# TensorE's loops written out in both stages, with some loads and GpSimd steps put elsewhere

**Profiler page.** One profiled execution on the slowest core, in us unless ns is written; L12 is line 12 of the kernel. 1 busy time (PEld: TensorE's weight loads), 2 busy tenths in 40 slices (PEclk: granted clock), 3 DMA queues, 4 the chain that ended last, 5 costly groups with the idle time before them and its releaser, 6 DMA issues. The chain is left out here.

```text
span 3265.6 us, 39428 instructions
## 1 busy us (share of the span) xinstructions
PE 3116.2 (95%) x14899; PEld 1704.5 (52%) x14899; DVE 2064.6 (63%) x2799; ACT 1113.9 (34%) x1760; POOL 1687.6 (52%) x759
## 2 busy tenths in 40 slices
PE   5999999999999999999849999999999999999999
PEld 3556566565555665665524444444444444444444
DVE  4898998899989999999943344334344334334312
ACT  4665665656556665555311011101001011011100
POOL 5788898898878988988532122112112212212210
PEclk8999999999999999999969999999999999999999
DMA  5334434334344454343156313232332322322110
GB/s 210 135 113 149 152 125 160 132 143 161 126 161 155 145 168 150 112 142 126 65 196 226 126 66 115 88 104 88 104 105 77 113 85 100 107 84 101 71 52 26
DMA packets 145638, 397.02 MB, mean 122 GB/s; under 512 B 12272, under 2 KB 28784, under 8 KB 129904
## 3 DMA queue, kind: packets, MB, share of 16 engines
q1 hardware_dynamic: 145456, 394.43, 34.7%
HBM read 308.15 MB, written 86.25 MB: 121 GB/s over the span
## 5 line engine op out<-in xcount | busy, mean ns | idle before, releaser
L1315 PE MATMUL ps<-w_hi,h_hi 128*128 128x512 f16 x2048 | 780.8, 381 | 21.5 <-issue 18.0
L1317 PE MATMUL ps<-w_hi,h_lo 128*128 128x512 f16 x2048 | 780.3, 381 | 0.0
L1316 PE MATMUL ps<-w_lo,h_hi 128*128 128x512 f16 x2048 | 780.3, 381 | 0.0
L1201 POOL TENSOR_TENSOR xt<-xt,vl 128x2048 f32<-128x2048 f32 x32 | 144.1, 4504 | 1021.2 <-DMA xt<-x_scratch 756.9
L811 PE MATMUL ps<-op,it 128*128 128x512 f32 x1024 | 447.3, 595 | 12.8 <-DVE op L957 12.8
L1427 DVE SCALAR_TENSOR_TENSOR xt<-ps,w_back,xt 128x512 f32<-128x512 f32 x128 | 95.8, 749 | 388.5 <-PE ps L1317 387.4
L736 PE MATMUL ps<-wt,fp 128*128 128x512 f16 x1536 | 338.2, 380 | 1.4 <-DVE wt L924 1.4
L1315 PEld LDWEIGHTS ps<-w_hi,h_hi 128*128 128x128 f16 x2048 | 201.4, 98 | 260.4 <-issue 30.3
L1317 PEld LDWEIGHTS ps<-w_hi,h_lo 128*128 128x128 f16 x2048 | 201.2, 98 | 244.3 <-issue 4.6
L811 PEld LDWEIGHTS ps<-op,it 128*128 128x128 f32 x1024 | 195.2, 191 | 247.4 <-issue 230.4
L1316 PEld LDWEIGHTS ps<-w_lo,h_hi 128*128 128x128 f16 x2048 | 201.3, 98 | 230.0 <-issue 4.6
(11 more groups left out here) (176 smaller groups left out, 5828.3 us busy)
## 6 DMA issues: line engine op xcount, KB each, us to landing
sg<-lora_ab SPq DMA_DIRECT2D x112, 512.0 KB, 4.3
cg<-ctx SPq DMA_DIRECT2D x32, 1024.0 KB, 5.2
xv<-x SPq DMA_DIRECT2D x32, 1024.0 KB, 5.2
x_scratch<-xv SPq DMA_DIRECT2D x32, 1024.0 KB, 5.6
xt<-x_scratch SPq DMA_DIRECT2D x32, 1024.0 KB, 4.9
out<-xt SPq DMA_DIRECT2D x32, 1024.0 KB, 3.9
xg<-x SPq DMA_DIRECT2D x30, 1024.0 KB, 8.7
xrow<-x SPq DMA_DIRECT2D x24, 1024.0 KB, 6.3
```

The source lines that it names most:

```text
L1201: nc.gpsimd.tensor_tensor(xt[:, k, :], xt[:, k, :], vl[:, :], ALU.add).then_inc(vl_ok, 1)
L1315: nc.tensor.matmul(ps[:, c, :], h_hi[:, k, i, :], w_hi[:, i, cols], start=(i == 0), stop=False)
L1316: nc.tensor.matmul(ps[:, c, :], h_hi[:, k, i, :], w_lo[:, i, cols], start=False, stop=False)
L1317: last = nc.tensor.matmul(ps[:, c, :], h_lo[:, k, i, :], w_hi[:, i, cols], start=False, stop=(i == KT - 1))
```

**Old kernel.**

| | us |
|---|---|
| timed runs (3) | 3266.36, 3270.66, 3274.55; median 3270.66 |
| profiled execution | 3267.37 |
| its span, first to last instruction | 3265.6 |
| TensorE busy | 3116.2 |
| VectorE busy | 2064.6 |
| GpSimd busy | 1687.6 |
| ScalarE busy | 1113.9 |
| mean granted TensorE clock | 0.982 |

**Task.**

```python
x = x + autocorrelation(layernorm(x), ctx, ctx)     # 8 heads
x = x + ffn(layernorm(x), gate, kernel, bias, lora_A, lora_B, lora_A_shared, lora_B_shared)
```

**Modification.** SP queue: in a step of b = 0 to 3 the adapter block (and its gate) is issued behind the weight row `xrow` and no longer as the first thing. The mask `nyq` is loaded behind the first table and counts on that table's semaphore `s_ft`; ScalarE waits for both at its start and no longer for all tables, TensorE for the three other tables.

GpSimd, start of the kernel: `subtract_row(0, 1)` stands behind `rest_of_q(0, 0)`, so `first_rows(0)` (the power that gives the row scales) comes earlier; `corr_sums(0, 0)` stands ahead of `rest_of_u(0, 1)`.

TensorE: all three loops are Python loops, so the steps are written out in the program, with constants in their waits and addresses. The other engines keep their loops.

```diff
                     def step(b, g, more, lead, far, last, rows, convert):
                         n = GPB * b + g
-                        if not convert:
-                            load_adapter(b, g)
                         if far:
                             load_row(*ahead(b, g, 3))
                             load_query(*ahead(b, g, 3))
                         if not convert:
                             sp.wait_ge(row_used, n + 1)
                             sp.dma_start(xrow[:, :], w_t[n]).then_inc(s_wx, 16)
+                            load_adapter(b, g)
...
                     sp.dma_start(ft[:, :, :, :], fwd_tab).then_inc(s_ft, 16)
+                    sp.dma_start(nyq[:, :], nyq_mask).then_inc(s_ft, 16)
...
                     sp.dma_start(fp[:, :, :, :, :], fwd_pair).then_inc(s_tabs, 16)
-                    sp.dma_start(nyq[:, :], nyq_mask).then_inc(s_tabs, 16)
...
                     subtract_row(0, 0)
                     rest_of_u(0, 0)
-                    subtract_row(0, 1)
                     first_rows(0)
                     fold_q(0, 0)
                     rest_of_q(0, 0)
+                    subtract_row(0, 1)
                     fold_q(0, 1)
+                    corr_sums(0, 0)
                     rest_of_u(0, 1)
-                    corr_sums(0, 0)
                     first_rows(1)
...
-                    act.wait_ge(s_ft, 16)
+                    act.wait_ge(s_ft, 32)
...
                     high_of_u(0, 0)
-                    act.wait_ge(s_tabs, 64)
                     store_spectrum(0, 0, 1)
...
-                    pe.wait_ge(s_tabs, 64)
+                    pe.wait_ge(s_tabs, 48)
                     q_spectrum(0, 0)
...
-                    with pe.Fori(1, B // 2) as b:
+                    for b in range(1, B // 2):
                         for g in range(GPB):
                             step(b, g, True, True)
                     for g in range(GPB):
                         step(B // 2, g, True, True, g == 0)
-                    with pe.Fori(B // 2 + 1, B - 1) as b:
+                    for b in range(B // 2 + 1, B - 1):
                         for g in range(GPB):
                             step(b, g, True, True)
...
-                    with pe.Fori(1, B - 1) as b:
+                    for b in range(1, B - 1):
                         for t in range(TT):
                             step(b, t, True, True)
```

**After the run.** Run time went down by 1.2%.

The changed kernel takes 3232.21 us (median of 4 timed runs, 3230.89 to 3233.4) against 3270.62 us before (4 runs). The ratio is 0.9883, 95% interval [0.9866, 0.99]. The forecast was 3228, with 3216 to 3245 as its range. The kernel before, run again beside the experiments, had medians of 3265.87 to 3269.43 us, so the 38 us between the two medians above are at the high end; the profiled executions differ by 34.1. The profiled execution took 3233.24 us, its span 3231.4, mean clock 0.985.

The account below looks back on a forecast made before the run. TensorE, busy 3116.2 of 3265.6 us, was taken as the bound. Terms 27.4 + 0 + 5.0 + 8.4 = 40.8 us gave 3226.6 from the profiled execution, 3229.9 from the timed median; forecast 3228, range 3216 to 3245.

Parts of the forecast that it names:

- (a): Middle attention steps don't speed up, VectorE bounds them already; adapter move gives 3 us or less; 3233 us; chance 0.14.
- (b): Multiplication stage: store, reload, add and statistics chain at each iteration's first step replaces the back-edge wait; 3235.5 us; chance 0.12.
- What bounds the kernel: Whole kernel: TensorE busy 3116.2 of 3265.6 us; reachable waits are 18.0 us "issue", 11.0 us `eo`, and the start.
- Part 1: TensorE's multiplication loop written out: five back-edge periods become like straight ones, 27.4 us less, lower bound 20.
- what else is late at those places: Lower bound at multiplication back edges: adapter sums' slack falls from 6.17 to 0.5 us; up to 7.5 us given back.
- Part 2: TensorE's attention loops written out: worth 0, jumps hidden behind 32 queued fp32 matmuls; bounds 0 to 16 us.
- (c): Attention loops' jumps cost more than seen, removal pays 3 x 3.7 to 5.5 us; 3212 to 3217 us; chance 0.04.
- Part 3: Kernel start: earlier mask and moved GpSimd work start the first normalisation 5.0 us earlier; bounds 3.5 and 5.5.
- Part 4: Attention steps, b = 0 to 3: adapter block later brings the query earlier, removing most `eo` waits; 8.4 us, bounds 3 and 17.
- (d): Multiplication stage's five gaps come with other engines' back edges, which stay; 13.4 us remain, 3255 us; chance 0.05.
- (e): Written-out stages: straight code starves TensorE, late pieces cost 5.5 us each; 3310 us with 15 late; chance 0.03.

Follow-up runs that it names:

- the turned loop: Kernel before, loops kept, with `adapter_in` moved to the head of TensorE's multiplication loop body, behind the jump: 3258.28 us, ratio 0.9973.
- three kernels with the same jump: Multiplication loop kept: kernel before (3270.62 us); `adapter_in` moved behind the jump (3258.28 us); loop cut between chunks 2 and 3 (3241.46 us).
- the start's kernel: Kernel before with only the start changed (mask on its own semaphore, `subtract_row(0, 1)` and `corr_sums(0, 0)` moved on GpSimd): ratio 0.9985 [0.9974, 0.9996].

**Why the prediction was right, and where it was off.**

Forecast for the profiled execution 3226.6 us, measured 3233.24: 6.6 us less gain than the sum. The time alone could not have decided: 3232.2 lies between the forecast of 3228 and the 3233 and 3235.5 of rivals (a) and (b). The traces and the kernels with one part each do.

**What bounds the kernel.** Right: "issue" was TensorE's own jump, and it is gone from the list at once with that loop alone.

**Part 1, forecast 27.4 (20 to 27.4), measured 23.4.** The mechanism held, the five periods gave 27.2. The term was mis-sized at "what else is late at those places": I took the slack of the step behind the back edge, found 0.5 us left, and that was enough (0.65 to 2.5 us are left in the changed kernel). The step ahead of it has a longer chain (`vl`), 0.05 to 0.35 us of slack, and was in time before only because no fetch met its store. That is rival (b)'s mechanism, one step earlier, and half its price. Also off: "written out it fetches as much, in order, so I charge nothing". The amount was indeed no more (134 pieces of TensorE's code in the whole kernel before, 117 after), but their timing moved.

**Part 2, forecast 0, measured 0** in the attention stage, shown step by step by the kernel with the loops put back. (That the loops written out alone give the same sum to 0.1 us owes something to luck, as single steps differ by up to 4 us.) My reason, the queue of slow matmuls ahead of the jump, was completed by the turned loop: slow work is needed behind the jump too, for the second piece. Rival (c) is out. The Trainium skill ("Runtime: NRT & Kernel Launch", section "Instruction fetch mechanics") has a taken branch stall on the fetch of its target: the trace agrees that code is fetched at the jump in pieces of 16 KB, and disagrees that it must cost time; three kernels with the same jump idle 3.7, 2.4 and 0 us at it.

**Part 3, forecast 5.0 (3.5 to 5.5), measured 3.2 at the first transposes.** First q spectrum at 40.68 (forecast 39.6, before): the mask's issue and the table cost 0.8 us and not 0.5 (c spectrum at 17.29), and ScalarE came to the first normalisation at 26.64, not at 25.6. Then the 0.8 us of the slowed sums, which the prediction did not price at all. The 0.9 us that step 0 took back is scatter: step 0 lasts 50.93 to 51.75 us in six kernels with the old start, and 50.95 to 51.85 in five with the new one. The second transposes, behind both, stand at 138.9 to 140.1 and at 136.4 to 137.7, so the start gives some 2.4 us. By itself it gave 0.9985 [0.9974, 0.9996], 1.3 to 8.5 us.

**Part 4, forecast 8.4 (3 to 17), measured 9.2.** All eleven `eo` waits went, and what came next is what was named: waits for `wd` of 0.25 to 0.46 us in eleven of these steps, and steps mostly of 49.26 to 49.34 us (every fourth 48.9). In step 7 the query block is issued at 443.81 and ScalarE idles 4.20 us for it, not 7.32. Counted from the step's first transposes it is used at 19.2 us and no longer at 22.3, so it came 3 us earlier, more than the 1.1 to 2.3 of the prediction, and the largest `eo` wait, of which about 1 us was to stay, went too. Rival (a) is out.

**Rivals (d) and (e).** Both out: the gaps went with TensorE's multiplication loop alone, and no "issue" gap stands in the written-out code. But (e) asked the wrong question of straight code, whether it starves TensorE. Its fetches cost nothing to TensorE; they cost a store of another queue 1 to 2.5 us.

**The size of the miss** owes something to luck: the losses of parts 1 and 3 and the seam between the stages (+0.75) all fell on one side, and part 4 gave only 0.8 us more than forecast.

**What to carry to other kernels.**

A hardware loop is not slow by itself: with its jump where TensorE had several us of long instructions on both sides, it cost nothing here. After a change of code layout look at every chain with under 2 us of slack, not only at the one behind the place that was changed, and issue a load that has no need to wait ahead of the wait, not behind it.

**What the runs showed of the hardware.**

- A 16 KB piece of TensorE's code fetched beside a 1 MB store lengthens store-to-reload from 3.9 to 4.1 us to 5.2 to 6.6 us, though it has 1.6% of the bytes. It holds up one of the store's 16 streams: 15 are done at 3.6 us as always, the last at 4.6 to 5.9. Not tried was a store that is smaller or differently spread.
- The position of code in the program can move a stage by several us with no change in its work: 64 instructions that only wait for what is already there made the multiplication stage 5.3 us longer (1473.4 us for 1468.1, one execution each). With the attention loops written out alone it had 1502.8 us for 1491.5, in the slowest of ten executions.
- After a jump TensorE needs two pieces of code. With 0.03 us matmuls ahead it idles 3.7 us and then has 1.9 us more of matmuls, some of them at 1.2 GHz; with matmuls 0.22 us apart ahead and short ones behind 2.4 us; with matmuls 0.22 us apart on both sides 0.
- VectorE and GpSimd, in fp32 additions and subtractions that both read two SBUF operands, take turns by whole instructions: GpSimd's two, about 2.3 us each alone, and VectorE's two of 1.2 us end at 71.33, as in strict alternation (64.51 + 2.3 + 1.2 + 2.3 + 1.2 = 71.5, an estimate from the rows above). The Trainium skill ("SBUF — State Buffer", section "SBUF: two separate sides") states that the two engines share a port pair by an exclusive lock, held for the whole instruction; the trace agrees.
- The clock makes a gap dearer than its length. In the kernel with the adapter alone, whose TensorE code is that of before, two of the five back-edge periods are 50.4 us and not 52.7. Their gaps are 2.94 and 2.96 us for 3.5 to 3.7, and no matmul behind them runs at half speed:

```profile
2071.54:2121.96 50.42, 47.48 (x266) 22.89 (x266) 19.57 (x31) 7.36 (x8) 12.97 (x4) 1.00 0.18 64
2263.95:2316.66 52.71, 49.17 (x266) 23.27 (x266) 19.57 (x31) 7.36 (x8) 12.97 (x4) 0.97 0.16 61
```

  The length of the gap doesn't decide it alone: in the start's kernel the clock fell behind one of 2.98 us.
- Left open: the second period of the multiplication stage, which was 49.9 to 55.3 us over the kernels. TensorE's wait for VectorE in it is 2.49 us, with the clock at 1.00, in the shortest, and 4.98 us, with the clock at 0.94, in the longest; what sets that wait was not looked for.
